# Gated cross-attention kernel: keyed scores as three products of rounded operands, key pairs one iteration ahead, and a new order on four engines

## The chip, the cores and the metric

The kernel runs on one NeuronCore of a Trainium2 chip. The metric is the device time of one execution in microseconds (us). The core has four compute engines that work side by side and wait for one another through semaphores: PE (TensorE, matrix products), DVE (VectorE), ACT (ScalarE) and POOL (GpSimd). SP (SyncE) only issues DMAs, one after the other. SBUF is the on-chip memory, PSUM the eight banks that PE writes.

## The reference, cut to what matters

`x` is 8 batches of 512 rows of 256 numbers, `ctx` 8 batches of 64 keys of 256. There are 16 heads of 16 numbers; keys and values are the same projected tensor. The second half is a feed-forward product in fp8.

```python
z  = layernorm(x)
q  = split_heads(z @ Wq.T + bq)          # 16 heads, 512 queries
k  = split_heads(ctx @ Wq.T + bq)        # 64 keys; the values are the same
s  = where(mask == 0, -1e9, q @ k.T / 4)
a  = softmax(s) @ k
x1 = x + tanh(g_xattn) * (merge(a) @ Wo.T + bo)
u8 = fp8(bf16(layernorm(x1)) / s_in)
y  = bf16(u8 @ fp8(kernel / s_k) * s_in * s_k) + bias
out = x1 + tanh(g_ffn) * y
```

## The kernel before, in words

Each batch is one turn of the work; the eight batches overlap as a software pipeline whose order is written out by hand for every engine. In iteration `i` of the main loop the keyed scores of batch `c = i`, the scores by query of batch `f = i + 1`, the query projection of `g = i + 2`, the layernorm of `h = i + 3`, the output projection of `r = i - 1` and the feed-forward of `t = i - 2` go on side by side. Iterations 0 to 5 stand in the loop; those of c = 6 and c = 7 and the tail are written out behind it.

The scores are made twice. `scores_by_query` (L1155; four tiles of 128 queries, alternating between the two double banks `score0` and `score1`) multiplies a rounded query `q_hi` by rounded keys `k_hi`, only so that DVE's `row_max` (L859) finds the maximum over the keys. `split_max` (L862) writes the negated maximum as two bf16 parts, first a CAST (L867), then a subtraction (L870). PE turns it (`negmax_transpose`, L1182), ACT copies it (`shift_copy`, L635), and `scores_by_key` (L1186) then makes the scores with the keys on the partitions, mask and shift included, for four pairs of heads at a time (m = 0, then m = 1): four bf16 products for the mask (L1198), four fp32 products of 32 rows each of `k_pairs` and `qf` (L1200), four bf16 products for the shift (L1203). ACT's `exp` (L581, four a batch, two head pairs each) follows. Both kinds of scores use the same four banks, so the order around one batch is a ring: keyed scores, exps, scores by query of the next batch, maxima, split, transpose, keyed scores.

The query: `q_project` (L1140) leaves q in `front_ps`; DVE's `q_float` (L854) adds the bias and writes fp32 `qf`; ACT's `q_high` (L576) rounds `qf` to `q_hi`. For batch 0 ACT does both from PSUM (L568, L571). The next use of `front_ps` waits for `q_float`. `key_pairs` (L603, ACT) spreads the keys of a batch over head pairs, late in the iteration before their use.

The way of the softmax denominators: `weigh_values` (L1218) makes the weighed values and denominators in `pv_ps` and `den_ps` for m = 0 and m = 1; ACT copies them (L611, L614); SP moves the denominators together (L351); DVE's `reciprocals` (L883) inverts them; SP stores the result in DRAM (L364), issues four copies of weighed values (L358) and reads the reciprocals back, spread (L370); POOL's `attend` (L442, two instructions) multiplies. PE's `out_project` (L1259) follows in two halves, DVE's `residual` (L906) and `second_stats` (L967, L972), POOL's `second_deviation` (L482 to L488), ACT's `second_norm` (L543), and so on to `output` (L917) on DVE. POOL's order in an iteration is: second_deviation(t, 1), first_deviation(h), mask_bias (L415), attend, block_keys (L435, which makes `k_hi`), add_output_bias (L452, one instruction of 1024 numbers a partition), second_deviation(r, 0).

## Time and profile before

| what | us |
|---|---|
| median of three runs | 178.95 |
| lowest and highest | 178.54, 179.13 |
| profiled execution, its own time | 178.55 |
| its span | 176.6 |
| outside the span | 1.95 |
| DVE's CAST (L867) ends, iterations 1 to 6 | 55.38, 72.96, 90.62, 108.39, 125.46, 142.51 |

The last line is how this text marks the iterations: X(i) is the moment at which the CAST in the split of batch i + 1 ends, so X(1) is 55.38 and X(6) is 142.51. Times in the rows are us from the start of the span. A row of the timeline says start, duration, engine, line, operation, output<-inputs, shape and count; a bracket at its end says how long the engine was idle before it and for whom it waited. Rows that are merged (x2, x4) give the time from the start of the first to the end of the last.

### The profile page before, as it was taken

Reading aid. Unit: us, or ns where it says so; the run is one execution under the profiler, and the core shown is the slowest. Engines: PE = TensorE matmul, PEld = TensorE weight load, DVE = VectorE, ACT = ScalarE, POOL = GpSimd, SP = SyncE. Lnnn points to the kernel's source line nnn. Section 1 sums busy time; section 2 is a strip of 40 time slices with the busy share of each in tenths; the row PEclk is TensorE's granted clock in tenths of the full one; section 3 lists DMA queues with packets and bytes.
Section 4 is the critical chain, followed back from the end, with each engine's and each line's share of the span. In section 5 each row is a group of like instructions: output and inputs, shape, how many; then the busy total and the mean of one; then the engine's idle time right before and its main releaser. Section 6 shows DMA issues by size and latency. Waiting matters only on the chain.

```text
span 176.6 us, 3657 instructions
## 1 busy us (share of the span) xinstructions
PE 157.7 (89%) x1173; PEld 88.8 (50%) x1174; DVE 139.9 (79%) x295; ACT 129.9 (74%) x225; POOL 99.3 (56%) x138
## 2 busy tenths in 40 slices
PE   7988799989988989999999999999999889999830
PEld 2535432554456435853585358535853545378510
DVE  2655987877999919996999699749968897458994
ACT  2049799695875699969996999699579937862770
POOL 1748085923685688458944895459356914254600
PEclk9999999999999999999999999999999999999995
DMA  5976990012501174116512661164117412600046
GB/s 156 274 210 202 382 312 20 4 25 45 172 17 36 36 149 95 33 43 175 185 33 44 156 209 33 36 153 152 33 38 168 138 37 59 203 15 0 0 144 216
DMA packets 23250, 19.59 MB, mean 111 GB/s; under 512 B 9792, under 2 KB 19520, under 8 KB 23232
## 3 DMA queue, kind: packets, MB, share of 16 engines
q1 hardware_dynamic: 23232, 19.37, 38.7%
q8 instruction: 10, 0.16, 0.4%
q14 instruction: 8, 0.07, 0.1%
HBM read 11.56 MB, written 4.42 MB: 91 GB/s over the span
## 4 chain that ended last, share of the span: by engine, by line
PE 52%; DVE 26%; issue 8%; ACT 8%; POOL 2%; DMA 2%; ACTq 0%; DVEq 0%; POOLq 0%
DVE negmax L859 9%; PE front_ps L1140 9%; PE score L1200 8%; ACT probs L581 5%; PE score L1198 4%; PE score L1169 3%; PE den_ps L1259 3%; PE pv_ps L1259 3%; DVE negmax_b L867 2%; DVE z_lo L876 2%; PE pv_ps L1218 2%; PE score L1175 2%; PE score L1203 2%; PE rear_ps L1283 2%; DVE x_all L961 2%
## 5 line engine op out<-in xcount | busy, mean ns | idle before, releaser
L859 DVE TENSOR_REDUCE negmax<-score 128x16 f32<-128x1024 f32 x32 | 37.7, 1219 | 13.3 <-PE score L1175 13.3
L581 ACT ACTIVATE probs<-score 128x1024 f32<-128x1024 f32 x32 | 30.9, 1017 | 5.0 <-PE score L1203 4.8
L442 POOL TENSOR_TENSOR att<-rden_wide,pv 128x512 f32<-128x512 f32 x14 | 17.6, 1279 | 6.6 <-DMA rden_wide<-rden_scratch 6.4
L452 POOL TENSOR_TENSOR x_all<-x_all,bo_tg 128x1024 f32<-128x1024 f32 x8 | 19.0, 2370 | 0.0
L1175 PE MATMUL score<-k_hi,q_hi 64*128 64x256 f32 x128 | 18.6, 370 | 0.0
L1200 PE MATMUL score<-qf,k_pairs 32*128 32x512 f32 x128 | 18.2, 640 | 0.0
L415 POOL TENSOR_SCALAR mbias<-mask_ti 128x512 bf16<-128x512 int32 x8 | 15.8, 1980 | 3.6 <-PE score L1203 3.2
L482 POOL TENSOR_SCALAR vare<-mv 128x2 f32<-128x2 f32 x12 | 2.8, 230 | 26.5 <-DVE mv L972 26.5
L1169 PE MATMUL score<-cb,mbias 64*128 64x512 bf16 x64 | 12.5, 384 | 3.6 <-DVE negmax L859 1.6
L1218 PE MATMUL pv_ps<-probs,v_ones 64*32 64x512 f32 x112 | 15.2, 600 | 0.5 <-ACT weighed L614 0.5
L1218 PE MATMUL den_ps<-probs,v_ones 64*32 64x512 f32 x112 | 15.2, 601 | 0.0
L543 ACT ACTIVATE u<-x_all,minus_mean,rstd 128x256 bf16<-128x256 f32 x24 | 13.1, 594 | 2.6 <-POOL minus_mean L488 2.3
L854 DVE TENSOR_SCALAR qf<-front_ps,bq 128x512 f32<-128x512 f32 x14 | 10.2, 732 | 5.5 <-PE front_ps L1140 5.5
L535 ACT ACTIVATE z<-x_all,minus_mean,rstd 128x256 f32<-128x256 f32 x28 | 14.5, 592 | 0.0
L842 DVE BATCH_NORM_STATS2 stats<-x_all 128x6 f32<-128x256 f32 x32 | 11.1, 410 | 4.1 <-DMA x_all<-in_x_dram 4.1
L576 ACT ACTIVATE q_hi<-qf 128x512 fp32r<-128x512 f32 x14 | 8.8, 626 | 7.0 <-DVE qf L854 7.0
L419 POOL TENSOR_SCALAR vare<-mv 128x4 f32<-128x4 f32 x8 | 2.2, 278 | 19.9 <-DVE mv L847 19.6
L1175 PEld LDWEIGHTS score<-k_hi,q_hi 64*128 64x128 f32 x128 | 12.7, 190 | 0.6
L1169 PEld LDWEIGHTS score<-cb,mbias 64*128 64x128 bf16 x64 | 3.4, 92 | 18.3 <-issue 17.0
L640 ACT ACTIVATE y<-rear_ps,sc 128x512 bf16<-128x512 f32 x12 | 8.2, 682 | 5.4 <-PE rear_ps L1283 5.4
L1198 PE MATMUL score<-mbias,cb 64*128 64x512 bf16 x64 | 10.4, 382 | 1.2 <-ACT probs L581 0.4
L1140 PE MATMUL front_ps<-z_hi,wq_hi 128*128 128x512 f32 x24 | 10.7, 447 | 0.2 <-DVE z_lo L876 0.2
(186 smaller groups left out, 390.9 us busy)
## 6 DMA issues: line engine op xcount, KB each, us to landing
rden_wide<-rden_scratch SPq DMA_DIRECT2D x14, 256.0 KB
out_dram<-x_all SPq DMA_DIRECT2D x6, 512.0 KB, 3.5
mask_ti<-in_mask_t_dram SPq DMA_DIRECT2D x16, 128.0 KB, 3.7
x_all<-in_x_dram SPq DMA_DIRECT2D x1, 2048.0 KB, 12.3
pv<-weighed SPq DMA_DIRECT2D x56, 32.0 KB, 2.0
x_all<-in_x_dram SPq DMA_DIRECT2D x3, 512.0 KB, 7.9
out_dram<-x_all SPq DMA_DIRECT2D x4, 256.0 KB, 2.1
x_all<-in_x_dram SPq DMA_DIRECT2D x2, 256.0 KB, 2.8
```

Source lines behind the costliest of these rows:

```text
L415: pool.tensor_scalar(mbias[p][:], mask_ti[p][:], 0.0, MASKED, ALU.is_equal, ALU.mult).then_inc(mt_ready, 1)
L442: pool.tensor_tensor(att[:, m], rden_wide[:, m], pv[r % 2][:, m], ALU.mult).then_inc(att_ready, 1)
L452: pool.tensor_tensor(x_all[:, f], x_all[:, f], bo_tg[:].unsqueeze(1).broadcast_to((P, TILES, D)), ALU.add).then_inc(xres_ready, 1)
L535: ins = nc.scalar.activation(z[:, n], x_all[:, e, n], ACT.Identity, bias=minus_mean[:, n:n + 1], scale=rstd[:, n:n + 1])
L581: nc.scalar.activation(probs[:, 2 * g:2 * g + 2], score[g % 2][:, :].rearrange("p (a s) -> p a s", a=2), ACT.Exp, scale=float(DK) ** -0.5) ...
L859: nc.vector.tensor_reduce(negmax[:, n], score[n % 2][:, :].rearrange("p (h j) -> p h j", h=H), AX_X, ALU.max, negate=True).then_inc(max_do ...
L1140: ins = mm(dst[:, :], a[:, k, m * P:(m + 1) * P], b[:, k], start=(n == 0), stop=(n == len(steps) - 1))
L1169: mm(score[t % 2][:, g * S:(g + 1) * S], mbias[p][rows, q_cols], key_ident[rows].unsqueeze(1).broadcast_to((64, 4, P)), start=True, stop=F ...
L1175: ins = mm(dst, q_hi[rows, m, q_cols], k_hi[p][rows, m].rearrange("p i j -> p (i j)"), start=False, stop=(m == 1))
L1198: mm(dst[j], key_ident[rows], mbias[p][rows], start=True, stop=False)
L1200: mm(dst[j], k_pairs[p][pairs[j], m].rearrange("p h j -> p (h j)"), qf[p][pairs[j], m], start=False, stop=False)
L1218: ins = mm((pv_ps, den_ps)[q][32 * j:32 * j + 32, :], v_ones[c % 2][rows, pair], probs[rows, pair], start=True, stop=True)
```

## The change

- `scores_by_key`: instead of four fp32 products it makes twelve of rounded operands (fp32r): keys `kp_hi` by `q_hi`, `kp_hi` by `q_lo`, `kp_lo` by `q_hi`, in three waves of four.
- The query: ACT's `q_high` now rounds straight from PSUM, with the bias. DVE's `q_low` takes the place of `q_float`: it writes `q_lo` = q + bias - `q_hi`, after `q_high`, also for batch 0. ACT's fp32 copies for batch 0 go. `front_ps` is free after `q_low`.
- Keys: ACT's `key_pairs` writes `kp_hi` and stands one iteration ahead; two new POOL instructions a batch (`key_pairs_low`, 256 numbers a partition each) make `kp_lo`, at the head of POOL's iteration. In iteration 0 they stand ahead of `add_output_bias`, which there gets a wait for the split of batch 1.
- DVE's order: `second_stats(r, 0)` ahead of `reciprocals`; `output` ahead of `q_low(f, 1)`; in the tail `output(5, 0)` is earlier, `add_bias(5, 1)` and `output(5, 1)` stand ahead of `last_second_norm(1)`.
- PE's order: `weigh_values(c, 1)` ahead of `scores_by_query(f, 2)`; in the tail three filler products after each of the last two transposes.

```diff
-                for j in range(PAIRS_PER_HALF):
-                    mm(dst[j], k_pairs[p][pairs[j], m].rearrange("p h j -> p (h j)"), qf[p][pairs[j], m], start=False,
-                       stop=False)
+                for keys, queries in ((kp_hi, q_hi), (kp_hi, q_lo), (kp_lo, q_hi)):
+                    if keys is kp_lo:
+                        wait(pe, kplo_ready, c + 1)
+                    for j in range(PAIRS_PER_HALF):
+                        mm(dst[j], keys[p][pairs[j], m].rearrange("p h j -> p (h j)"), queries[p][pairs[j], m], start=False,
+                           stop=False)
...
             def q_high(f, m):
-                wait(act, qf_ready, 2 * f + m + 1)
-                wait(act, a_done, 4 * f)
-                nc.scalar.activation(q_hi[:, m], qf[f % 2][:, m], ACT.Copy).then_inc(qhi_ready, 1)
+                wait(act, q_done, 2 * f + m + 1)
+                wait(act, b_done, 4 * f - 4)
+                nc.scalar.activation(q_hi[f % 2][:, m], front_ps[:, :], ACT.Identity, bias=bq[:, m:m + 1]).then_inc(qhi_ready, 1)
...
+            def q_low(f, m):
+                wait(dve, qhi_ready, 2 * f + m + 1)
+                src = first_q[m] if f == 0 else front_ps
+                nc.vector.scalar_tensor_tensor(q_lo[f % 2][:, m], src[:, :], bq[:, m:m + 1],
+                                               q_hi[f % 2][:, m].bitcast(F32), ALU.add, ALU.subtract).then_inc(qlo_ready, 1)
...
+            def key_pairs_low(f):
+                wait(pool, kpairs_ready, f + 1)
+                wait(pool, b_done, 4 * f - 4)
+                wait(pool, kplo_ready, f)
+                shape = (P, HALVES, 2, KEYS)
+                pool.tensor_tensor(kp_rest[:], kT[:, :, f, 0].unsqueeze(2).broadcast_to(shape), kp_hi[f % 2][:].bitcast(F32),
+                                   ALU.subtract).then_inc(kprest_done, 1)
+                wait(pool, kprest_done, f + 1)
+                pool.tensor_tensor(kp_lo[f % 2][:], kp_rest[:], own_in_pair.unsqueeze(1).unsqueeze(3).broadcast_to(shape),
+                                   ALU.mult).then_inc(kplo_ready, 1)
...
+                if i > 0:
+                    key_pairs_low(f)
...
+                if i == 0:
+                    key_pairs_low(f)
+                    wait(pool, nm_ready, f + 1)
...
                 if has(r):
                     residual(r, 0)
+                    second_stats(r, 0)
                 reciprocals(c)
-                if has(r):
-                    second_stats(r, 0)
-                q_float(g, 0)
+                q_low(g, 0)
...
                 scores_by_query(f, 1)
+                weigh_values(c, 1)
                 scores_by_query(f, 2)
-                weigh_values(c, 1)
                 scores_by_query(f, 3)
```

DVE, iteration 4, from the CAST of the split to the query's half m = 0 of batch 6. Before:

```order
L867 CAST negmax_b<-negmax 128x16x16
L870 TENSOR_TENSOR negmax_b<-negmax,negmax_b 128x16x16
L906 SCALAR_TENSOR_TENSOR x_all<-pv_ps,tgate,x_all 128x512
L883 RECIPROCAL rden_rows<-den_rows 128x64
L967 BN_STATS stats<-x_all 128x6 x2
L972 BN_AGGR mv<-stats 128x2 x2
L854 TENSOR_SCALAR qf<-front_ps,bq 128x512
```

DVE at the same place in the changed kernel:

```order
L881 CAST negmax_b<-negmax 128x16x16
L884 TENSOR_TENSOR negmax_b<-negmax,negmax_b 128x16x16
L920 SCALAR_TENSOR_TENSOR x_all<-pv_ps,tgate,x_all 128x512
L981 BN_STATS stats<-x_all 128x6 x2
L986 BN_AGGR mv<-stats 128x2 x2
L897 RECIPROCAL rden_rows<-den_rows 128x64
L868 SCALAR_TENSOR_TENSOR q_lo<-front_ps,bq,q_hi 128x512
```

The reciprocals moved behind the four statistics instructions, and the last one reads `q_hi` as well.

POOL, from the end of one iteration into the next (iterations 2 to 4 alike; add_output_bias, second_deviation of the newer batch, second_deviation of the older one). Before:

```order
L452 TENSOR_TENSOR x_all<-x_all,bo_tg 128x1024
L482 TENSOR_SCALAR vare<-mv 128x2
L484 TENSOR_TENSOR rstd<-vare,minus_half 128x2
L486 TENSOR_TENSOR minus_mean<-mv,rstd 128x2
L488 TENSOR_SCALAR minus_mean<-minus_mean 128x2
L482 TENSOR_SCALAR vare<-mv 128x2
```

POOL at the same place in the changed kernel:

```order
L465 TENSOR_TENSOR x_all<-x_all,bo_tg 128x1024
L495 TENSOR_SCALAR vare<-mv 128x2
L497 TENSOR_TENSOR rstd<-vare,minus_half 128x2
L499 TENSOR_TENSOR minus_mean<-mv,rstd 128x2
L501 TENSOR_SCALAR minus_mean<-minus_mean 128x2
L445 TENSOR_TENSOR kp_rest<-kT,kp_hi 128x256
L448 TENSOR_TENSOR kp_lo<-kp_rest,cf 128x256
L495 TENSOR_SCALAR vare<-mv 128x2
```

Two instructions came in between the two second_deviations; add_output_bias keeps its place.

## Rows read from the trace of the kernel before

**Rows 1.** Page, part 1: each engine's busy us, share of span, instructions.

```profile
PE 157.7 (89%) x1173; PEld 88.8 (50%) x1174; DVE 139.9 (79%) x295; ACT 129.9 (74%) x225; POOL 99.3 (56%) x138
```

**Rows 2.** Timeline, DVE, iteration 4, after the maxima of batch 5.

```profile
107.21 1.18 DVE L867 CAST negmax_b<-negmax 128x256 bf16<-128x256 f32 x1
108.42 0.42 DVE L870 TENSOR_TENSOR negmax_b<-negmax,negmax_b 128x256 bf16<-128x256 f32 x1
108.77 0.74 DVE L906 SCALAR_TENSOR_TENSOR x_all<-pv_ps,tgate,x_all 128x512 f32<-128x512 f32 x1
109.43 0.54 DVE L883 RECIPROCAL rden_rows<-den_rows 128x64 f32<-128x64 f32 x1
109.89 0.69 DVE L967 BATCH_NORM_STATS2 stats<-x_all 128x6 f32<-128x256 f32 x2
110.61 0.25 DVE L972 BATCH_NORM_AGGREGATE mv<-stats 128x2 f32<-128x6 f32 x2
```

**Rows 3.** Timeline, POOL's add_output_bias and DVE's CAST, iterations 4, 5 and 6.

```profile
105.87 2.37 POOL L452 TENSOR_TENSOR x_all<-x_all,bo_tg 128x1024 f32<-128x1024 f32 x1
...
124.87 0.59 DVE L867 CAST negmax_b<-negmax 128x256 bf16<-128x256 f32 x1
...
139.26 2.38 POOL L452 TENSOR_TENSOR x_all<-x_all,bo_tg 128x1024 f32<-128x1024 f32 x1
...
142.22 0.29 DVE L867 CAST negmax_b<-negmax 128x256 bf16<-128x256 f32 x1
```

**Rows 4.** Timeline, DVE's reciprocals and the attend that follows each, iterations 1 and 5.

```profile
56.42 0.54 DVE L883 RECIPROCAL rden_rows<-den_rows 128x64 f32<-128x64 f32 x1
...
66.98 2.52 POOL L442 TENSOR_TENSOR att<-rden_wide,pv 128x512 f32<-128x512 f32 x2 [0.57 <-DMA rden_wide<-rden_scratch]
...
126.50 0.54 DVE L883 RECIPROCAL rden_rows<-den_rows 128x64 f32<-128x64 f32 x1
...
136.80 2.50 POOL L442 TENSOR_TENSOR att<-rden_wide,pv 128x512 f32<-128x512 f32 x2 [1.50 <-DMA rden_wide<-rden_scratch]
```

**Rows 5.** Timeline, POOL: the attend that follows the reciprocals of rows 2.

```profile
119.48 2.51 POOL L442 TENSOR_TENSOR att<-rden_wide,pv 128x512 f32<-128x512 f32 x2
```

**Rows 6.** Timeline, PE, one scores_by_key and the projection behind it, iteration 4.

```profile
94.34 1.14 PE L1200 MATMUL score<-qf,k_pairs 32*128 32x512 f32 x8
95.30 0.39 PE L1203 MATMUL score<-shift,cb 32*128 32x512 bf16 x4
95.62 0.50 PE L1140 MATMUL front_ps<-z_hi,wq_hi 128*128 128x512 f32 x1
95.96 0.40 PE L1140 MATMUL front_ps<-z_hi,wq_lo 128*128 128x512 f32 x1
96.20 0.39 PE L1140 MATMUL front_ps<-z_lo,wq_hi 128*128 128x512 f32 x1
```

**Rows 7.** Timeline, ACT, iteration 5: layernorm of x1, then exp.

```profile
115.62 1.09 ACT L543 ACTIVATE u<-x_all,minus_mean,rstd 128x256 bf16<-128x256 f32 x2
...
117.29 1.94 ACT L581 ACTIVATE probs<-score 128x1024 f32<-128x1024 f32 x2
```

**Rows 8.** Timeline, POOL: second_deviation(t, 1) opens iteration 4.

```profile
96.31 0.22 POOL L482 TENSOR_SCALAR vare<-mv 128x2 f32<-128x2 f32 x1 [1.39 <-DVE mv L972]
```

**Rows 9.** Groups by line and shape: busy us, mean ns, idle before.

```profile
L435 POOL TENSOR_TENSOR k_hi<-kT,cf 128x512 fp32r<-128x512 f32 x8 | 8.5, 1060 | 0.2
```

**Rows 10.** Timeline, iteration 0: PE's mask products of two scores_by_query, POOL's later attend.

```profile
32.16 0.39 PE L1169 MATMUL score<-cb,mbias 64*128 64x512 bf16 x2
...
33.05 0.39 PE L1169 MATMUL score<-cb,mbias 64*128 64x512 bf16 x2 [0.27 <-DVE negmax L859]
...
49.37 2.52 POOL L442 TENSOR_TENSOR att<-rden_wide,pv 128x512 f32<-128x512 f32 x2 [1.49 <-DMA rden_wide<-rden_scratch]
```

**Rows 11.** Timeline, DVE, the tail.

```profile
167.18 0.74 DVE L917 SCALAR_TENSOR_TENSOR x_all<-yb,tgate,x_all 128x512 f32<-128x512 bf16 x1
167.84 0.42 DVE L911 TENSOR_TENSOR yb<-y,bias_b 128x512 bf16<-128x512 bf16 x1
```

More of the change, by code:

```diff
@@ L497, in _ @@
             mask_bias_by_key(1)
+            key_pairs_low(0)
             first_deviation(2)
@@ L703, in _ @@
                 if i == 0:
+                    q_high(1, 0)
                     first_norm(2)
@@ L711, in _ @@
                 if i == 0:
-                    q_high(1, 0)
                     q_high(1, 1)
@@ L980, in _ @@
             first_stats(1)
+            q_low(0, 0)
+            q_low(0, 1)
             row_max(0, 0)
@@ L993, in _ @@
                 if i == 0:
-                    q_float(1, 0)
+                    q_low(1, 0)
                 if has(h):
                     first_stats(h)
-                q_float(f, 1)
                 if has(t - 1):
@@ L1003, in _ @@
                     prepare_ffn(2)
+                q_low(f, 1)
                 row_max(f, 0)
@@ L1028, in _ @@
             c, f, r, t = B - 2, B - 1, B - 3, B - 4
-            q_float(f, 1)
             output(t - 1, 0)
             output(t - 1, 1)
+            q_low(f, 1)
             row_max(f, 0)
@@ L1055, in _ @@
             add_bias(t, 0)
+            output(t, 0)
             late_residual(0, 0)
@@ L1064, in _ @@
             last_second_norm(0)
-            output(t, 0)
             add_bias(t, 1)
+            output(t, 1)
             last_second_norm(1)
-            output(t, 1)
             late_add_bias(0, 0)
@@ L1120, in z_transpose @@
                 else:
-                    wait(pe, qf_ready, 2 * f)
+                    wait(pe, qlo_ready, 2 * f)
                 for t in range(TILES):
@@ L1132, in q_project @@
                 if f > 0 and m == 1:
-                    wait(pe, qf_ready, 2 * f + 1)
+                    wait(pe, qlo_ready, 2 * f + 1)
                 dst = first_q[m] if f == 0 else front_ps
@@ L1174, in scores_by_query @@
                         dst = score[t % 2][:, g * S + m * 256:g * S + (m + 1) * 256]
-                        ins = mm(dst, q_hi[rows, m, q_cols], k_hi[p][rows, m].rearrange("p i j -> p (i j)"), start=False,
+                        ins = mm(dst, q_hi[p][rows, m, q_cols], k_hi[p][rows, m].rearrange("p i j -> p (i j)"), start=False,
                                  stop=(m == 1))
@@ L1327, in late_ffn_project, with keep_clock @@
                 ins.then_inc(late_ffn_done[n], 1)
-            def keep_clock():
-                wait(pe, vblk_ready, 2)
-                for n in range(7):
-                    mm(rear_ps[:, :], warm[:, 0:P], warm[:], start=True, stop=True)
+            def keep_clock(bank, count):
+                for n in range(count):
+                    mm(bank, warm[:, 0:P], warm[:], start=True, stop=True)
             pe.wait_ge(warm_ready, 1)
@@ L1378, in _ @@
                 if i == 0:
-                    keep_clock()
+                    wait(pe, vblk_ready, 2)
+                    keep_clock(rear, 7)
                     negmax_transpose(f)
@@ L1427, in _ @@
             late_u_transpose(1, 0)
+            keep_clock(front, 3)
             late_ffn_project(1, 0)
             late_u_transpose(1, 1)
+            keep_clock(front, 3)
             late_ffn_project(1, 1)
```

36 lines of the change are left out of this document (14 added, 22 removed).

## The prediction

> **What bounds the kernel now.** I read the page's busy shares first: PE leads with 89% [rows 1], so fewer PE cycles look like the gain. The chain of waits and then the timelines of each engine say otherwise for most of the loop: between iterations 2 and 5 the same period of 17.1 to 17.8 us (the ends of the CAST in the table) comes out on PE, on DVE and on POOL, and the question is which ring is the tightest.
>
> Look at DVE behind the maxima: the CAST of 256 numbers takes 1.18 us [rows 2], while the same instruction takes 0.29 us in iteration 6 [rows 3]. It ends at 108.39, 0.15 us after POOL's add_output_bias ends (105.87 + 2.37 = 108.24); in iteration 5 it takes 0.59. In iteration 6 add_output_bias ends at 141.64, the CAST starts at 142.22 and is short [rows 3]. So the CAST cannot run beside add_output_bias: POOL, not the maxima, sets when the split ends. X(i) is that end.
>
> POOL's place has two possible reasons. One is its own chain, which runs from second_deviation(t, 1) at 96.31 [rows 8] without a gap to 108.24. The other is DMA: attend waits for the reciprocals to come back. From the end of the reciprocals to attend it took 66.98 - 56.96 = 10.02 us in iteration 1 and 136.80 - 127.04 = 9.76 in iteration 5, both with attend idle for the DMA [rows 4]; in iteration 4 at most 119.48 - 109.97 = 9.51, with no idle time in front of attend [rows 2, 5]. From attend to the end of the CAST it is 125.46 - 119.48 = 5.98 us [rows 3, 5], and from there to the end of the reciprocals 109.97 - 108.39 = 1.58 [rows 2]. So this ring costs 1.58 + 9.6 + 5.98 = 17.2 us, half a microsecond under the period of 17.7 that POOL's own chain gives (108.39 - 90.62 = 17.77).
>
> **The change, part by part.**
>
> Three products. The fp32 products hold PE 95.30 - 94.34 = 0.96 us. No row shows three waves of rounded 32-row products. The nearest are the projection's, also rounded: 95.96 - 95.62 = 0.34 us for the first, where the weights are not loaded yet, then 0.24 each [rows 6]: 0.34 + 2 x 0.24 = 0.82, a gain of 0.14 to 0.16 per call; I take 0.15. Bounds: every wave pays 0.34, 1.02 in all, a loss of 0.06; or 0.24 each, 0.72, a gain of 0.24. Sixteen calls give 2.4 us of PE time (from a loss of 1 to a gain of 3.8), but in the loop it lies beside other work: exp(c, 2) starts at 117.29, behind the layernorm that starts at 115.62 [rows 7] when POOL has its factors, and those hang on DVE and POOL. Only the two calls of batch 7, where neither DVE's older outputs nor POOL stand in front of the exps, are on the path: 2 x 0.15 = 0.3.
>
> The Trainium skill ("TensorE: Matmul & The Clock Gate", Part 3: Packing small matmuls) says that a weight load overlaps with running products only when their row groups differ, and each wave reuses the row groups of the one before. By that rule the three waves would cost the upper bound of 1.02, and the kernel would be 0.4 us slower than I forecast; the projection's rows, in one row group, speak against it.
>
> The query. ACT's q_high waits for PE instead of DVE; DVE pays q_low, one PSUM and one SBUF operand like the residual of the same size (0.74), for q_float of about the same length: nothing. q_low(g, 0) now waits for ACT's shift_copy and q_high behind the transpose. DVE comes to it 2.5 us after X (110.86 - 108.39), enough for a short transpose and two short ACT instructions: hidden; I allow 0.3 if PE is late.
>
> Key pairs. On POOL two instructions of 256 numbers: block_keys takes 1060 ns for 512 [rows 9], so about 0.6 each, 1.3 with the wait between them (bounds 1.1 and 2.2). They stand ahead of second_deviation(t, 1), where POOL was idle 1.39 us [rows 8], and the earlier statistics below widen this to about 2.2. Hidden; at the upper bound still nearly so. If not, what is over goes into POOL's chain. On ACT the pair instructions leave the place ahead of shift_copy and fill a wait for POOL: nothing.
>
> weigh_values(c, 1) earlier. It waits for ACT's copies of the first half, so PE stands a little and hands over the third tile about 0.4 us late to DVE; DVE would feel it, were the CAST not blocked anyway: nothing in iterations 1 to 5. In iteration 0 it helps: it starts behind the tile of 32.16, not behind that of 33.05 [rows 10], 0.9 us sooner, so the denominators leave sooner, and attend, which waited for them until 49.37, starts 0.8 us sooner: X(1) = 54.6 instead of 55.38. Bounds 0 and 0.9; POOL's added wait in iteration 0 lies in idle time.
>
> The statistics ahead of the reciprocals. This is the largest term. It delays the reciprocals by the statistics, 110.86 - 109.97 = 0.89 us (from 109.89 to 110.86, less 0.08 of overlap) [rows 2]. Behind them wait SP's store, the four copies and the spread that stand in SP's queue, attend, add_output_bias, and so the next CAST. The DMA ring becomes 17.16 + 0.89 = 18.05 us, longer than POOL's chain of 17.7. What it gives, factors for ACT 0.9 us sooner and so an earlier exp(c, 0), ends at the blocked CAST.
>
> The sum. X(1) = 54.6, then 18.05 each: 72.6, 90.7, 108.7, 126.8, against 72.96, 90.62, 108.39, 125.46: first 0.3 ahead, at last 1.3 behind. In iteration 6 attend starts at 126.8 + 2.47 + 9.6 = 138.9, two attends (2.46) and add_output_bias (2.38) later, with the 0.15, X(6) = 143.9 against 142.51. I carry + 1.35. The keyed scores of batch 7 give back 0.3. In the tail output(5, 0) moves into a gap and norm(1) keeps its start, while the outputs behind it lose one slot: 167.84 - 167.18 = 0.66 us [rows 11]. PE's fillers follow its last transposes, where it waits for others anyway: nothing. Together 1.35 - 0.3 - 0.66 = + 0.4: 178.55 becomes 178.95 by the profiled execution's own time. The median lies 0.4 above that execution; on it the forecast is **179.3**, which a measurement of this kernel (0.3%, or 0.54 us) can't tell from no change.
>
> **The rivals.**
>
> Slower: the DMA trip gets longer. The transposed load of `u` is issued by ACT's layernorm, whose time does not move, so its many small packets now meet the spread of the reciprocals for 0.9 us more. For: the trip was 10.02 us in iteration 1. Against: at most 9.51 in iteration 4. With 9.9 us the five trips add 1.5: + 1.9, 180.8. It decides above 9.65 us a trip.
>
> Faster: the trip is short. With 9.1 us POOL's chain of 17.7 bounds the loop again, X(5) is about 125.2, the CAST of iteration 6 ends 0.9 sooner than before: - 0.9 - 0.3 - 0.66 = - 1.9, 177.1. For: the bound of 9.51; against: both measured trips.
>
> Faster: the CAST starts first. In iteration 1 it would start about 53.0 and add_output_bias at 52.1. If DMA is 1 us later or the maxima are that much sooner, the CAST runs in 0.29 us, ahead of the blocker, and the ring of iteration 1 loses 1.6 us: about - 1.1, 177.9. The Trainium skill ("SBUF — State Buffer", Who interferes with whom) says that of two such instructions the one that issues first blocks the other for its whole length; rows 3 agree for one order and show no case of the other.
>
> Nothing happens: PE is the bound after all and each call counts. Then 2.4 + 0.66 = 3 us, 175.9. Against it speaks the CAST's length.
>
> **How the numbers follow.** Forecast (within 0.3%) 0.30; long trip, or the key pairs in POOL's way, 0.34; short trip 0.20; CAST first 0.10; PE the bound 0.06. So faster 0.36, same 0.30, slower 0.34. The likeliest single trip length gives 179.3. The range from 177.0 to 181.0 takes in the short and the long trip and leaves out PE as the bound and trips over 10 us.
>
> **What would show it.** Right: L1217 holds PE about 0.8 us a call, yet the CASTs still end 0.15 us after L465, and their distance is about 18.0; attend is idle for the DMA in iterations 2 to 5, which before it was not in 2 to 4; the tail's last DVE stretch is 0.66 shorter. Wrong: a CAST of 0.29 us in iterations 1 to 5; attend without idle time; key_pairs_low running into second_deviation(t, 1).

## The result, and the profile after

| | us |
|---|---|
| before, median of 4 runs | 178.98 |
| changed, median of 4 runs (lowest, highest) | 182.68 (181.71, 183.58) |
| ratio, 95% interval | 1.0214 [1.0186, 1.0243] |
| forecast | 179.3, 177.0 to 181.0 |

The kernel became 3.7 us slower, and the prediction was wrong: outside its range, where it had "no change" as the likeliest case. The profiled execution took 183.58 us (span 181.8), the slowest of the four, so the rows below carry 5.0 us over the profiled execution of before, 1.3 of which the median doesn't have. Ratios, here and below, leave out the few executions in a slower state that any kernel can fall into.

X(i), the end of the split's CAST, shows where the time goes:

| i | 1 | 2 | 3 | 4 | 5 | 6 | X(6) to the end of the span |
|---|---|---|---|---|---|---|---|
| before | 55.38 | 72.96 | 90.62 | 108.39 | 125.46 | 142.51 | 34.1 |
| forecast | 54.6 | 72.6 | 90.7 | 108.7 | 126.8 | 143.9 | 0.96 less |
| measured | 55.08 | 73.04 | 91.53 | 110.01 | 128.43 | 148.58 | 33.2, 0.9 less |

Up to X(3) and in the tail the forecast held within 0.9 us. What it missed lies between X(3) and X(6), 3.85 us in all, most of it in the last period, which took 20.15 us against 17.1.

The page of the changed kernel, parts 1 and 2 (busy us and share; the granted clock of PE in tenths, 40 slices):

```profile
PE 158.2 (87%) x1242; PEld 92.3 (51%) x1244; DVE 140.5 (77%) x297; ACT 128.9 (71%) x223; POOL 113.8 (63%) x154
...
PEclk9999999999999999999999999999999699999997
```

PE is busy as long as before [rows 1] although its products got cheaper. POOL has 14.5 us more, 10.8 of them the key pairs. And one slice inside the loop, at 141 to 145 us, ran at a lower clock (the last slice, behind the work, is low before the change too).

DVE, iteration 4 (answers to [rows 2, 3]), and further rows to 134 us:

```profile
108.83 1.18 DVE L881 CAST negmax_b<-negmax 128x256 bf16<-128x256 f32 x1
...
110.39 0.74 DVE L920 SCALAR_TENSOR_TENSOR x_all<-pv_ps,tgate,x_all 128x512 f32<-128x512 f32 x1
111.16 0.75 DVE L981 BATCH_NORM_STATS2 stats<-x_all 128x6 f32<-128x256 f32 x2
111.95 0.25 DVE L986 BATCH_NORM_AGGREGATE mv<-stats 128x2 f32<-128x6 f32 x2
112.12 0.52 DVE L897 RECIPROCAL rden_rows<-den_rows 128x64 f32<-128x64 f32 x1
112.66 0.75 DVE L868 SCALAR_TENSOR_TENSOR q_lo<-front_ps,bq,q_hi 128x512 fp32r<-128x512 f32 x1
...
115.72 1.38 DVE L931 SCALAR_TENSOR_TENSOR x_all<-yb,tgate,x_all 128x512 f32<-128x512 bf16 x2
...
128.15 0.28 DVE L881 CAST negmax_b<-negmax 128x256 bf16<-128x256 f32 x1
...
131.76 0.75 DVE L868 SCALAR_TENSOR_TENSOR q_lo<-front_ps,bq,q_hi 128x512 fp32r<-128x512 f32 x1 [0.70 <-ACT q_hi L592]
132.43 1.72 DVE L925 TENSOR_TENSOR yb<-y,bias_b 128x512 bf16<-128x512 bf16 x2
```

The reciprocals end 112.64 - 110.01 = 2.63 us after X(4) instead of 1.58. The CAST of iteration 5 takes 0.28: there the maxima are late, not POOL. Behind X(5) q_low waits 0.70 for ACT, and add_bias behind it takes 1.72 us instead of 0.75.

POOL (answers to [rows 3, 4, 5]); L455 is attend, L465 add_output_bias, L445 and L448 the key pairs, L495 and L497 second_deviation(t, 1):

```profile
104.02 2.52 POOL L455 TENSOR_TENSOR att<-rden_wide,pv 128x512 f32<-128x512 f32 x2 [0.22 <-DMA rden_wide<-rden_scratch]
...
107.49 2.37 POOL L465 TENSOR_TENSOR x_all<-x_all,bo_tg 128x1024 f32<-128x1024 f32 x1
...
114.13 0.73 POOL L445 TENSOR_TENSOR kp_rest<-kT,kp_hi 128x256 f32<-128x256 f32 x1
114.94 0.61 POOL L448 TENSOR_TENSOR kp_lo<-kp_rest,cf 128x256 fp32r<-128x256 f32 x1
115.89 0.63 POOL L495 TENSOR_SCALAR vare<-mv 128x2 f32<-128x2 f32 x1 [0.34 <-DVE mv L986]
116.60 1.07 POOL L497 TENSOR_TENSOR rstd<-vare,minus_half 128x2 f32<-128x2 f32 x1
...
121.89 1.27 POOL L455 TENSOR_TENSOR att<-rden_wide,pv 128x512 f32<-128x512 f32 x1 [1.05 <-DMA rden_wide<-rden_scratch]
...
132.39 0.73 POOL L445 TENSOR_TENSOR kp_rest<-kT,kp_hi 128x256 f32<-128x256 f32 x1
133.19 0.67 POOL L448 TENSOR_TENSOR kp_lo<-kp_rest,cf 128x256 fp32r<-128x256 f32 x1
```

The attends ahead of X(4), X(5) and X(6) now wait for their DMA (0.22, 1.05 and 0.28 us), the one ahead of X(3) does not; the forecast had all four of them wait. The rows nobody had forecast are 115.89 and 116.60: before, the first small instruction took 0.22 us [rows 8] and the second one 0.72:

```profile
96.61 0.72 POOL L484 TENSOR_TENSOR rstd<-vare,minus_half 128x2 f32<-128x2 f32 x1
```

Now they take 0.63 and 1.07 us, in just the time in which DVE's output (115.72 to 117.10) runs. And add_bias (132.43 to 134.15) takes 0.97 us too long in just the time of the key pairs (132.39 to 133.86).

ACT (answers to [rows 7]) and PE (to [rows 6]), then the windows view from 138 to 146 us (length; busy us and instructions of PE, PEld, DVE, ACT, POOL; granted clock; DMA share; GB/s), of the changed kernel and of the kernel before:

```profile
118.30 1.09 ACT L562 ACTIVATE u<-x_all,minus_mean,rstd 128x256 bf16<-128x256 f32 x2 [1.19 <-POOL minus_mean L501]
...
119.87 1.92 ACT L597 ACTIVATE probs<-score 128x1024 f32<-128x1024 f32 x2
...
138.38 1.09 ACT L562 ACTIVATE u<-x_all,minus_mean,rstd 128x256 bf16<-128x256 f32 x2 [2.44 <-POOL minus_mean L501]
...
139.95 1.92 ACT L597 ACTIVATE probs<-score 128x1024 f32<-128x1024 f32 x2
```

```profile
113.66 0.50 PE L1217 MATMUL score<-q_hi,kp_hi 32*128 32x512 f32 x4
114.00 0.40 PE L1217 MATMUL score<-q_lo,kp_hi 32*128 32x512 f32 x4
114.23 0.40 PE L1217 MATMUL score<-q_hi,kp_lo 32*128 32x512 f32 x4
114.47 0.39 PE L1220 MATMUL score<-shift,cb 32*128 32x512 bf16 x4
...
141.10 0.39 PE L1184 MATMUL score<-cb,mbias 64*128 64x512 bf16 x2 [2.56 <-ACT probs L597]
...
143.09 1.03 PE L1235 MATMUL pv_ps<-probs,v_ones 64*32 64x512 f32 x1
```

```profile
138.00:146.00 8.00, 5.08 (x54) 2.25 (x40) 3.31 (x4) 6.86 (x12) 7.38 (x6) 0.79 0.49 133
```

```profile
138.00:146.00 8.00, 7.01 (x64) 3.86 (x64) 7.19 (x15) 4.75 (x10) 4.03 (x5) 1.00 0.24 68
```

These rows show a second ring beside the one through attend, which the forecast had passed over. From X it runs through DVE's residual(r, 1) and second_stats(r, 1), POOL's second_deviation(t, 1), ACT's second_norm(t, 1), exp(c, 2) behind it in ACT's queue, PE's scores by query, the maxima, and the next CAST. Its first part, X to exp(c, 2), was 8.9 us in iteration 5 before (117.29 - 108.39) and is 9.86 now; in iteration 6 it was 9.51 and is 11.52. In iteration 6 PE also stands idle for 2.56 us, and then the granted clock falls from 2.4 to 1.2 GHz (0.79 of the full clock on average over the window; a weigh_values product takes 1.03 us instead of 0.61). From exp(6, 2) to X(6) it takes 8.63 us instead of 7.54.

### The profile page after: what moved, and what is told of

Same layout as the page of the kernel before. It is cut to its first block, busy times and chain, and to the rows that moved or that the text cites. A ratio compares the mean times of both kernels' runs of the same rounds, so it can differ in the third digit from the quotient of the medians.

```text
span 181.8 us, 3813 instructions
## 1 busy us (share of the span) xinstructions
PE 158.2 (87%) x1242; PEld 92.3 (51%) x1244; DVE 140.5 (77%) x297; ACT 128.9 (71%) x223; POOL 113.8 (63%) x154
## 4 chain that ended last, share of the span: by engine, by line
PE 32%; DVE 27%; ACT 15%; issue 15%; POOL 7%; DMA 2%; ACTq 0%; POOLq 0%; DVEq 0%
ACT probs L597 6%; DVE negmax L873 5%; PE pv_ps L1235 4%; PE front_ps L1155 3%; POOL rstd L497 3%; DVE x_all L920 3%; PE score L1217 2%; PE score L1184 2%; DVE yb L925 2%; DVE negmax_b L881 2%; ACT q_hi L592 2%; PE pv_ps L1276 2%; DVE stats L981 2%; DVE z_lo L890 2%; PE score L1190 2%
## 5 line engine op out<-in xcount | busy, mean ns | idle before, releaser
L455 POOL TENSOR_TENSOR att<-rden_wide,pv 128x512 f32<-128x512 f32 x14 | 17.5, 1275 | 5.9 <-DMA rden_wide<-rden_scratch 5.8
L868 DVE SCALAR_TENSOR_TENSOR q_lo<-front_ps,bq,q_hi 128x512 fp32r<-128x512 f32 x14 | 10.4, 743 | 13.3 <-ACT q_hi L592 13.2
L465 POOL TENSOR_TENSOR x_all<-x_all,bo_tg 128x1024 f32<-128x1024 f32 x8 | 19.0, 2371 | 2.2 <-DVE negmax_b L884 2.2
L1235 PE MATMUL pv_ps<-probs,v_ones 64*32 64x512 f32 x112 | 16.0, 632 | 3.9 <-ACT weighed L630 3.9
L495 POOL TENSOR_SCALAR vare<-mv 128x2 f32<-128x2 f32 x12 | 3.6, 296 | 23.9 <-DVE mv L986 23.9
L1235 PE MATMUL den_ps<-probs,v_ones 64*32 64x512 f32 x112 | 16.1, 634 | 0.0
L554 ACT ACTIVATE z<-x_all,minus_mean,rstd 128x256 f32<-128x256 f32 x28 | 14.5, 594 | 0.0
L421 POOL TENSOR_SCALAR vare<-mv 128x4 f32<-128x4 f32 x8 | 3.4, 424 | 13.1 <-DVE mv L862 12.9
L592 ACT ACTIVATE q_hi<-front_ps,bq 128x512 fp32r<-128x512 f32 x14 | 9.5, 677 | 1.3 <-PE front_ps L1155 1.3
L497 POOL TENSOR_TENSOR rstd<-vare,minus_half 128x2 f32<-128x2 f32 x12 | 9.7, 810 | 1.0
```

Of the source, the lines that this page charges most:

```text
L455: pool.tensor_tensor(att[:, m], rden_wide[:, m], pv[r % 2][:, m], ALU.mult).then_inc(att_ready, 1)
L465: pool.tensor_tensor(x_all[:, f], x_all[:, f], bo_tg[:].unsqueeze(1).broadcast_to((P, TILES, D)), ALU.add).then_inc(xres_ready, 1)
L497: pool.tensor_tensor(dev, vare2[:, half], minus_half[:, half], ALU.pow).then_inc(rstd2_done, 1)
L554: ins = nc.scalar.activation(z[:, n], x_all[:, e, n], ACT.Identity, bias=minus_mean[:, n:n + 1], scale=rstd[:, n:n + 1])
L592: nc.scalar.activation(q_hi[f % 2][:, m], front_ps[:, :], ACT.Identity, bias=bq[:, m:m + 1]).then_inc(qhi_ready, 1)
L1235: ins = mm((pv_ps, den_ps)[q][32 * j:32 * j + 32, :], v_ones[c % 2][rows, pair], probs[rows, pair], start=True, stop=True)
```

## The experiments

All ratios are to the kernel before, which was run again beside each group (medians 178.76 to 179.02), with their 95% interval. Theory D is that of the forecast: the late reciprocals lengthen the DMA ring. The rival says that the second ring, or the new operations themselves, are the loss.

| run | what it is | median us | ratio |
|---|---|---|---|
| a_rec | changed, reciprocals first again | 183.36 | 1.0253 [1.0231, 1.0274] |
| a_out | changed, output behind q_low again | 181.44 | 1.0140 [1.0114, 1.0166] |
| a_wv | changed, third tile first again | 182.92 | 1.0200 [1.0158, 1.0242] |
| a_order | changed, all three undone | 184.12 | 1.0296 [1.0260, 1.0331] |
| o_q | a_order, q_low behind add_bias | 178.39 | 0.9966 [0.9942, 0.9989] |
| o_kplo | a_order, no key pairs on POOL | 180.33 | 1.0068 [1.0044, 1.0092] |
| a_exp | changed, exps ahead of the norm | 187.55 | 1.0470 [1.0425, 1.0514] |
| b_rec | before, statistics first | 182.23 | 1.0184 [1.0151, 1.0217] |
| b_out | before, output first | 180.68 | 1.0117 [1.0088, 1.0147] |
| b_wv | before, weigh_values(c, 1) earlier | 179.58 | 1.0056 [1.0036, 1.0076] |
| b_tail | before, DVE's new tail | 178.26 | 0.9994 [0.9967, 1.0021] |
| a_fill | changed, PE kept busy in iteration 6 | 182.19 | 1.0204 [1.0168, 1.0239] |
| a_rec_q | a_rec, q_low behind add_bias | 180.13 | 1.0078 [1.0050, 1.0105] |
| o_q_rec | o_q, statistics first | 180.60 | 1.0092 [1.0063, 1.0120] |
| a_q | changed, q_low behind add_bias | 181.15 | 1.0131 [1.0106, 1.0156] |
| b_ab | before, add_output_bias behind the split | 177.37 | 0.9909 [0.9875, 0.9943] |
| o_q_ab | o_q, the same | 176.78 | 0.9896 [0.9862, 0.9930] |
| best | o_q_ab, key pairs behind block_keys | 176.87 | 0.9885 [0.9863, 0.9906] |

### Undoing the orders in the changed kernel

a_rec, in DVE's program:

```diff
                 residual(r, 0)
-                second_stats(r, 0)
             reciprocals(c)
+            if has(r):
+                second_stats(r, 0)
             q_low(g, 0)
```

> The changed kernel with one part undone: in the loop DVE's reciprocals stand ahead of second_stats(r, 0) again. Theory D (DMA ring): in the changed kernel reciprocals end 2.63 us after the split's CAST (112.64 - 110.01) instead of 1.58, the trip to attend takes 9.87 and attend to CAST 5.99, 18.5 a period; without the 1.05 us attend starts earlier in iterations 4 to 6, and X(6) falls by about 3 us, the time by 2.5 to 3 us (about 180). Rival P (collisions): what sets the pace is POOL's own chain, lengthened by key_pairs_low and by small instructions that DVE's output blocks; then attend does not start earlier, its idle time for the DMA turns into none, and the time falls by under 0.8 us.

Measured: not faster than the changed kernel, so theory D alone does not explain the loss. The attend ahead of X(4) did lose its wait (104.16, without idle time), but the time did not move: X(4) is 110.14.

a_out (the same in the loop, and in the iteration behind it):

```diff
-            output(t - 1, 0)
-            output(t - 1, 1)
             q_low(f, 1)
+            output(t - 1, 0)
+            output(t - 1, 1)
```

> The changed kernel with one part undone: DVE's output(t-1) stands behind q_low(f, 1) again. Theory D: output's place only shifts POOL's small instructions, which have 0.2 to 1 us of slack before attend's DMA; only iterations 5 and 6, where second_norm(t, 1) holds exp(c, 2), gain: about 0.7 to 1.5 us in all. Rival P: output runs beside second_deviation or first_deviation in every iteration (vare 0.63 instead of 0.22, rstd 1.07 instead of 0.72: 0.75 us each time), so 5 x 0.75 = 3.7 us come back, the time near the one before (179). Against both: output now waits behind q_low, which waits for ACT, and then delays the maxima: slower than the changed kernel.

1.2 us back, which is within what theory D gave the second ring (0.7 to 1.5) and far from rival P's 3.7: X(6) is 145.90, and no slice of the clock inside the loop is low.

a_wv, in PE's program:

```diff
         scores_by_query(f, 1)
-        weigh_values(c, 1)
         scores_by_query(f, 2)
+        weigh_values(c, 1)
```

> The changed kernel with one part undone: in the loop PE makes weigh_values(c, 1) behind scores_by_query(f, 2) again. Theory D: the third maximum starts 0.6 us sooner (its idle time behind the second one goes), but the CAST behind it is blocked by add_output_bias in iterations 1 to 4: nothing there; iteration 5, whose CAST is free in the changed kernel, gains up to 0.6, and iteration 0 loses up to 0.3. Together the same within 0.5 us. Rival W (the maxima are the ring): 0.6 us in each of six iterations, 3 us faster.

Within the intervals the same. a_order undoes all three:

> All three order changes of the loop undone (reciprocals first, output behind q_low, weigh_values(c, 1) behind the third tile); three products, q_low behind q_high, key pairs one iteration ahead and the tail stay. If the orders alone make the loss, this is at or below the kernel before: 178.3 (178.95 less 0.66 for the tail), with theory D most of it from the reciprocals. Rival K (the key pairs on POOL and q_low's wait for ACT cost by themselves): it stays 1 to 2 us above the kernel before.

All orders undone has the highest median of the four, 5.3 us over the kernel before (its interval touches that of a_rec). So the new operations cost more than the orders, and the orders cover a part of that. Its DVE and its POOL timeline show what:

```profile
112.88 0.75 DVE L868 SCALAR_TENSOR_TENSOR q_lo<-front_ps,bq,q_hi 128x512 fp32r<-128x512 f32 x1 [0.89 <-ACT q_hi L592]
113.55 1.29 DVE L925 TENSOR_TENSOR yb<-y,bias_b 128x512 bf16<-128x512 bf16 x2
...
115.54 0.75 DVE L981 BATCH_NORM_STATS2 stats<-x_all 128x6 f32<-128x256 f32 x2
```

```profile
113.67 0.89 POOL L445 TENSOR_TENSOR kp_rest<-kT,kp_hi 128x256 f32<-128x256 f32 x1
114.64 0.68 POOL L448 TENSOR_TENSOR kp_lo<-kp_rest,cf 128x256 fp32r<-128x256 f32 x1
```

q_low stands idle for 0.89 us, which moves add_bias onto the key pairs (+ 0.54); the second statistics end 7.1 us after X, 1.5 later than in the kernel before.

### What the new operations cost

o_q is a_order with this edit:

```diff
-            q_low(g, 0)
             if has(t):
                 add_bias(t, 0)
                 add_bias(t, 1)
+            q_low(g, 0)
```

> a_order (184.1) with one edit: DVE's q_low(g, 0) stands behind add_bias(t, 0) and add_bias(t, 1). Theory Q (the head of the second statistics): in a_order q_low(g, 0) waits 0.89 us for ACT's q_high, which puts add_bias where POOL's key_pairs_low runs and blocks it (1.29 instead of 0.75); second_stats(r, 1), 5.6 us after X in the kernel before, ends 7.1 us after it, and POOL's second_deviation(t, 1), its gapless chain behind it, and ACT's second_norm(t, 1) with exp(c, 2) behind it all start 1.4 us later, every iteration. With the edit 0.9 to 1.4 us a period come back in iterations 2 to 6: 4 to 6 us, so 178 to 180. Rival N (the new products or the key pairs' POOL time themselves cost): at most 1 us comes back.

5.7 us back, and 0.34% faster than the kernel before. Its DVE timeline: add_bias fills the wait and ends before the key pairs begin.

```profile
110.28 0.73 DVE L925 TENSOR_TENSOR yb<-y,bias_b 128x512 bf16<-128x512 bf16 x2
111.25 0.75 DVE L868 SCALAR_TENSOR_TENSOR q_lo<-front_ps,bq,q_hi 128x512 fp32r<-128x512 f32 x1 [0.24 <-ACT q_hi L592]
```

o_kplo:

```diff
-            if i > 0:
-                key_pairs_low(f)
...
+            for p in range(2):
+                pool.memset(kp_lo[p][:].bitcast(F32), 0.0).then_inc(kplo_ready, 1)
...
-                        wait(pe, kplo_ready, c + 1)
+                        wait(pe, kplo_ready, 2)
```

> a_order with one thing left out: POOL doesn't make the rests of the key pairs; they are set to zero once at the start (so the third product adds nothing to the scores, but takes its time on PE as before). Theory Q: add_bias falls from 1.29 to 0.75 and 0.54 us a period come back, the 0.89 us wait of q_low stays: 2.5 to 3 us faster than a_order, 181 to 181.5. Rival N (the key pairs' 1.4 us on POOL are the loss): all 5 us come back, 179.

3.8 us back, between theory Q's 3 and rival N's 5. DVE's add_bias takes 0.75 us in every iteration, where in a_order it took 1.29, 1.29 and 1.72: that is 2.05 us. In a_order the key pairs held second_deviation(t, 1) in iteration 1 only; behind them it waited for DVE in the others (0.33, 1.35, 1.35 and 2.10 us). a_order's trace has the slice of low clock and o_kplo's has none, which may be part of the rest; that is not shown.

a_exp takes second_norm(t, 1) out of the exps' way:

```diff
-            second_norm(t, 1)
             q_high(f, 1)
             exp(c, 2)
             exp(c, 3)
+            second_norm(t, 1)
```

> The changed kernel with ACT's exp(c, 2), exp(c, 3) ahead of second_norm(t, 1) in the loop and behind it. Theory Q: in iterations 5 and 6 exp(c, 2) had its scores at 118.7 and 137.5 and started at 119.87 and 139.95, held by second_norm(t, 1), which waits for POOL; iteration 6 also lost about 1 us to PE at half clock behind its wait of 2.56 us. With the edit up to 1.1 and 2.4 us come back, and the clock stays up; the layernorm lands 2 us later and u_quantise holds weighed_copy(c, 1), which gives some of it back: 179.5 to 181.5. Rival D (attend's DMA sets iterations 5 and 6): nothing comes back, 182.7.

4.9 us slower, a miss of both theories (the same edit is made in the loop). The layernorm ends 3 us later, u_quantise then waits 1.22 us for the transposed load (at 108.88), and behind it stand the copies that free PE's weigh_values and feed the denominators. That the norm holds exp(c, 2) is not disproved by this, only that it can't be moved for nothing.

### One part at a time on the kernel before

b_rec moves second_stats(r, 0) ahead of reciprocals(c), the reverse of a_rec's edit.

> The kernel before with one part of the change: second_stats(r, 0) ahead of reciprocals. The forecast carried 1.35 us for this (a DMA ring of 18.05 us against a POOL chain of 17.7). Theory D: + 0.9 to + 1.8 us over the kernel before. Theory Q: POOL's chain in the kernel before has 0.9 to 1 us of slack behind the landing (83.57 against attend at 84.63, 101.64 against 102.39), and the statistics are sooner by 0.4: within 0.5 us in iterations 2 to 4, at most + 0.9 from iterations 1, 5 and 6.

3.3 us by the ratio, more than theory D asked. POOL's attend ahead of X(5) and X(6):

```profile
122.62 2.52 POOL L442 TENSOR_TENSOR att<-rden_wide,pv 128x512 f32<-128x512 f32 x2 [1.81 <-DMA rden_wide<-rden_scratch]
...
140.78 2.50 POOL L442 TENSOR_TENSOR att<-rden_wide,pv 128x512 f32<-128x512 f32 x2 [2.54 <-DMA rden_wide<-rden_scratch]
```

The DMA ring is real. X(2) to X(5) is 18.24 a period, against 18.05 forecast and 17.5 before; its X(6) is 145.75, 3.2 over before.

Its iteration 1 shows the rival "the CAST starts first", and what became of it:

```profile
53.31 2.43 POOL L452 TENSOR_TENSOR x_all<-x_all,bo_tg 128x1024 f32<-128x1024 f32 x1
```

```profile
53.14 0.36 DVE L867 CAST negmax_b<-negmax 128x256 bf16<-128x256 f32 x1
53.54 2.49 DVE L870 TENSOR_TENSOR negmax_b<-negmax,negmax_b 128x256 bf16<-128x256 f32 x1
```

The CAST ends at 53.50, 1.9 us sooner than before, but the subtraction behind it, the other half of the split, is blocked in its place: 2.49 us instead of 0.43. The split ends at 56.03, 0.2 us later than before. So a CAST ahead of add_output_bias is worth nothing when the subtraction then meets it, and X(1) is not the end of the split there.

b_out moves output(t - 1) ahead of q_float(f, 1), b_wv weigh_values(c, 1) ahead of scores_by_query(f, 2), b_tail takes over DVE's tail.

> The kernel before with one part of the change: DVE's output(t - 1) ahead of q_float(f, 1). Theory Q: output (two SBUF operands) now runs in the same moment as POOL's small instructions of second_deviation(t, 1) or first_deviation(h) and one blocks the other, 0.75 us each time as in the changed kernel; where it falls on second_deviation(t, 1) (iterations 5 and 6, without first_deviation) second_norm and exp(c, 2) are late by as much: + 1 to + 2.5 us over the kernel before. The forecast held this order for free: within 0.3 us.

2.1 us. DVE's output and POOL's second_deviation(t, 1) in iteration 5:

```profile
114.85 1.38 DVE L917 SCALAR_TENSOR_TENSOR x_all<-yb,tgate,x_all 128x512 f32<-128x512 bf16 x2
```

```profile
115.02 0.63 POOL L482 TENSOR_SCALAR vare<-mv 128x2 f32<-128x2 f32 x1 [1.38 <-DVE mv L972]
115.73 1.07 POOL L484 TENSOR_TENSOR rstd<-vare,minus_half 128x2 f32<-128x2 f32 x1
```

The same 0.63 and 1.07 as in the changed kernel: it is the order that does it, not the new operations.

> The kernel before with weigh_values(c, 1) ahead of scores_by_query(f, 2) alone. The forecast: - 0.8 us (X(1) comes 0.8 sooner through an earlier attend in iteration 0), and nothing in the others, since the CAST is blocked anyway. Theory Q: the gain at X(1) is lost by X(2), since what sets X(2) starts from the reciprocals and the second statistics; the third maximum is 0.7 us late where the CAST is free: 0 to + 1 us.

1.0 us slower. X(1) comes 0.5 us sooner (forecast 0.8) and X(2) 0.6 sooner, but the third maximum waits for PE, and from X(2) to X(5) the CAST is free or nearly so: the maxima set the period, at 18.0 us, and X(5) is 0.8 later than before:

```profile
105.14 2.36 DVE L859 TENSOR_REDUCE negmax<-score 128x16 f32<-128x1024 f32 x2 [0.62 <-PE score L1175]
...
108.01 0.28 DVE L867 CAST negmax_b<-negmax 128x256 bf16<-128x256 f32 x1
```

> The kernel before with DVE's new tail order alone (without PE's three filler products). The forecast: - 0.66 us (one slot of DVE's last stretch), ratio 0.9963. Rival: output(5, 0) pushes a residual behind it, the time stays within 0.2 us.

No difference that can be told. DVE's last stretch is 0.5 us shorter (166.87 to 173.83), but output(5, 0) pushes the stretch before it back by as much.

### The clock, and the parts together

a_fill repeats the eight products of weigh_values(6, 0) three times:

```diff
-            weigh_values(c, 0)
+            weigh_values(c, 0, 3)
             scores_by_query(f, 0)
...
-                for j in range(PAIRS_PER_HALF):
+                for j in list(range(PAIRS_PER_HALF)) * times:
```

> The changed kernel, with PE making the eight products of weigh_values(6, 0) three times over with the same result, so that it does not stand idle between 138.5 and 141.1 us; no engine waits for less or more. Theory C (the clock is a term of its own): in the profiled run of the changed kernel the products from 142.0 to 145 us ran at half clock (the same weigh_values took 1.06 us a wave instead of 0.61), and X(6) came 8.63 us after exp(6, 2) instead of 7.55; with PE busy the clock stays at its full level, X(6) comes 1 to 1.3 us sooner and the time is 181.3 to 181.8, with less spread than 181.7 to 183.6. Rival: the half clock lies beside the maxima and costs nothing: 182.7.

In its place the clock is a term: exp(6, 2) to X(6) takes 7.53 us instead of 8.63, at full clock:

```profile
138.00:146.00 8.00, 7.55 (x104) 3.86 (x101) 4.76 (x5) 7.67 (x13) 6.23 (x4) 1.00 0.64 160
```

The median fell by 0.5 us, the ratio by only 0.1%, and the intervals overlap; that the 1.1 us reaches the median is not shown. The next three combine what was found.

> The changed kernel with two edits: reciprocals ahead of second_stats(r, 0) again, and q_low(g, 0) behind the two add_bias. Output ahead of q_low(f, 1) and weigh_values(c, 1) ahead of the third tile stay. Theory Q: in a_rec the 1.05 us saved on the reciprocals was lost to q_low's wait for ACT and to POOL's key pairs; without both, what remains over the kernel before is output's place (+ 2.1 alone) and weigh_values (+ 0.8 alone), less 0.5: 180 to 181.5. Rival M (the moves don't add up, each ring hides the other): 182 or more, as in a_rec (183.4).

> o_q (178.4) with one part of the change put back: second_stats(r, 0) ahead of reciprocals. Theory D: the DMA ring of 2.63 + 9.6 + 5.99 = 18.2 us against o_q's period of 17.5: + 3 us as on the kernel before, 181 to 182, with attend idle for its DMA in iterations 3 to 6. Rival Q alone (the place of the statistics doesn't matter in the changed kernel, as a_rec seemed to say): 178.4.

> The changed kernel with one edit: q_low(g, 0) behind add_bias(t, 0) and add_bias(t, 1). In the changed kernel the statistics ahead of the reciprocals already cover most of q_low's wait for ACT (it starts 2.65 us after X, with 0 to 0.7 us of idle time), so this edit alone gives little: 0 to 1 us, 181.7 to 182.7; the DMA ring (18.2 to 18.5 us a period) stays. Rival: q_low's wait is the loss in every variant, then 179 to 180.5.

a_rec_q takes 180.13, 3.2 us less than a_rec and 1.0 less than a_q: with q_low out of the way the reciprocals' old place does pay. So a_rec had failed to help because q_low's wait for ACT, no longer covered by the statistics, took the place of the DMA ring. o_q_rec puts the statistics first into an otherwise mended kernel: 2.2 us slower than o_q, with attend idle for its DMA for 2.25 and 2.33 us ahead of X(5) and X(6) (in a profiled execution that took 182.44 us, the highest of its runs). So theory D holds there too. a_q gives 1.5 us, more than expected: q_low's wait behind X(5) and the block of add_bias go (X(6) 146.08 instead of 148.58), although its clock falls to the lower level too, from 141.4 to 144.6 us.

### Taking the blocker away

b_ab, in POOL's program; o_q_ab has the same wait:

```diff
             if i < B - 2:
+                wait(pool, nm_ready, f + 1)
                 add_output_bias(i)
```

> The kernel before, with POOL's add_output_bias waiting in every iteration of the loop until the split of the next batch is done (the wait that the change adds in iteration 0 alone). The CAST is then not blocked and takes 0.29 us, and attend no longer stands ahead of the split: X follows from exp(c, 2) alone, 8.9 us after X and 7.9 to 8.2 before the next X, a period of about 17 instead of 17.5. Against it second_deviation(r, 0) behind it starts 0.3 us later. Expected: - 1 to - 3 us, 176 to 178. If the period was never POOL's but that of the exps: no change.

> The same wait put into o_q, the changed kernel with the old orders and q_low(g, 0) behind the two add_bias. Expected: less than in b_ab, since exp(c, 2) comes 9.2 us after X there: 0 to - 2 us, 176.5 to 178.4. Key pairs, which stand behind second_deviation(r, 0), are 0.3 us later too and may block the second add_bias: then no gain.

0.9% and 1.0% faster than the kernel before. Every CAST of o_q_ab takes 0.27 to 0.30 us. The profiled execution of b_ab was the highest of its runs, with a low clock at 53 to 58 us, where PE had waited 2.16 us for attend; its trace doesn't size the gain. In that of o_q_ab X(6) is only 0.4 us earlier than before; which later step gives the rest stays open.

best also moves the key pairs of iterations 1 to 5:

```diff
-            if i > 0:
+            if i == B - 2:
                 key_pairs_low(f)
...
             if i < B - 2:
+                key_pairs_low(f)
                 wait(pool, nm_ready, f + 1)
                 add_output_bias(i)
```

> o_q_ab (176.8) with POOL's key_pairs_low(f) of iterations 1 to 5 behind block_keys(g), where POOL stands idle for 2.7 us until the split, instead of ahead of second_deviation(t, 1). If the key pairs cost by blocking add_bias (1.17 us instead of 0.75 for the two) and by holding second_deviation(t, 1), 0.2 to 0.6 us a period come back: 174.5 to 176.5. If the pair's two instructions run into the split's CAST there: no gain.

176.87: 1.15% [0.94, 1.37] faster than the kernel before and 3.2% faster than the changed kernel, but not told apart from o_q_ab. POOL in iteration 4 and the CAST beside it:

```profile
104.48 0.72 POOL L445 TENSOR_TENSOR kp_rest<-kT,kp_hi 128x256 f32<-128x256 f32 x1
105.27 0.61 POOL L448 TENSOR_TENSOR kp_lo<-kp_rest,cf 128x256 fp32r<-128x256 f32 x1
107.25 2.40 POOL L465 TENSOR_TENSOR x_all<-x_all,bo_tg 128x1024 f32<-128x1024 f32 x1 [1.37 <-DVE negmax_b L883]
```

```profile
106.44 0.28 DVE L880 CAST negmax_b<-negmax 128x256 bf16<-128x256 f32 x1
...
109.10 1.17 DVE L924 TENSOR_TENSOR yb<-y,bias_b 128x512 bf16<-128x512 bf16 x2
```

add_bias is still blocked (1.17), now by add_output_bias, until 109.65: what the new place of the key pairs could have given there is taken by it.

## Why the prediction was wrong

**The bound: right about the blocker, wrong about the rings.** "The CAST cannot run beside add_output_bias: POOL ... sets when the split ends" was right for iterations 1 to 4, in both kernels, and b_ab and o_q_ab, where the CAST is free, are faster. What failed is the conclusion that the ring through attend is the only one that counts. The ring through exp(c, 2) was as tight: in b_wv 0.6 us on it was enough to set the period, and in iterations 5 and 6 of the changed kernel it decides. The forecast waved it away in one clause ("ends at the blocked CAST"). Nor was "POOL's own chain" of 17.7 us POOL's alone: it starts with second_deviation(t, 1) at 96.31, which waits for DVE's second statistics [rows 8], 5.6 us after X(3). Whatever DVE does longer ahead of these lengthens POOL's chain and the exps' ring by as much.

**The products.** 0.82 us was the forecast for three waves, 114.47 - 113.66 = 0.81 is measured; the start of the second and third wave comes 0.34 and 0.23 us after the one before. By the rule of the Trainium skill ("TensorE: Matmul & The Clock Gate", Part 3: Packing small matmuls) that a load overlaps running products only when their row groups differ, the forecast had a bound of 1.02; the measurement decides against it. The two exps of batch 7 start 0.17 and 0.16 us sooner after their predecessors, together the 0.3 of the forecast.

**The query: sized at nothing, and the first step that failed.** "DVE comes to it 2.5 us after X, enough for a short transpose and two short ACT instructions." The margin was not there. In the changed kernel ACT's q_high ends 2.6 us after X(4), just in time, and 3.3 us after X(5), where q_low stands idle for 0.70 us. In a_order, with the statistics in their old place, it ends 3.3 us after X(4), and q_low stands idle for 0.89 us with the second statistics behind it. Moving it behind add_bias gave 5.7 us in a_order and 1.5 in the changed kernel.

**The key pairs: the place was right, the cover wrong.** They take 1.43 us against 1.3, in POOL's idle time, of which 0.34 stays (115.89). But they run beside DVE's add_bias, and block it: by 0.54 us in a_order, by 0.97 behind X(5) in the changed kernel. The forecast asked only who waits for POOL.

**Older outputs ahead of q_low: not priced at all.** Alone 2.1 us, through 0.75 us of block on second_deviation(t, 1) or, in iterations 3 and 4, on first_deviation (0.65 and 1.38 us for its first two, 0.24 and 1.04 before). This lengthens POOL's own chain too: ahead of X(3) the reciprocals had landed 0.9 us before attend started, and the period was still 18.49. The Trainium skill ("SBUF — State Buffer", Who interferes with whom), cited in the forecast for the CAST, says that a DVE instruction with two SBUF inputs contends with a GpSimd instruction that reads SBUF, and that the order of issue decides who waits. With rows 115.72, 115.89 and 116.60 the trace agrees; the forecast applied the rule to one pair, and not to the pairs that the change newly puts side by side.

**The statistics: mechanism right, size off.** + 1.35 was carried, 3.3 measured alone. The ring was 2.63 + 9.87 + 5.99 = 18.49 into X(4), where attend waited for it, instead of 18.05: 0.16 from the statistics, which don't overlap the residual any more, and 0.3 from the trip (9.87 us instead of 9.6). The other part is that the forecast netted 0.8 us of an earlier X(1) against it, which b_rec, without the earlier weigh_values, cannot have: its first split ends 0.2 us later than before. In the changed kernel X(1) is 0.3 us sooner and X(2) 0.1 later.

**weigh_values(c, 1).** "Nothing in iterations 1 to 5" with a gain of 0.8 in iteration 0; alone it costs 1.0 us. X(1) did come 0.5 us sooner. The third tile came 0.6 to 0.7 us late instead of 0.4, and the block that was to hide it is only 0.3 to 0.9 us from X(2) to X(5).

**The tail.** 0.66 was forecast; alone it gives nothing. In the changed kernel the part behind X(6) is 0.9 us shorter, 0.3 of it the products; there output(5, 0) does find a gap.

**The clock.** Behind PE's wait of 2.56 us in iteration 6 it fell to its lower level, and exp(6, 2) to X(6) took 1.1 us more in the profiled execution. No step of the forecast had the clock as a term. How much of the 3.7 us of the medians it is stays open.

The parts don't add up: alone they cost 3.3, 2.1 and 1.0 us, and the new operations with the old orders 5.3, together 11.7; the whole change costs 3.8. The statistics ahead of the reciprocals are the cover of q_low's wait, as a_rec and a_rec_q show. That the early outputs are worth something as a filling of the wait for the second q_low is a guess from the rows; no run separates it.

## What to carry to other kernels

Where one ring is bound by a blocked instruction, work out the length of every other ring through the same point before calling work "hidden": here a second one was about half a microsecond shorter, and delays of 0.5 to 1 us each fell on it. Ask also where a chain that seems to be one engine's own gets its first input. When an instruction with two SBUF operands moves on DVE, or one is added on POOL, list what the other engine runs in the same moment, small instructions too. And if a long instruction on POOL ends right before a blocked one on DVE, try letting it wait for that one, until the whole short piece is done, as the subtraction behind the CAST is blocked just as well: here this wait beat everything else, in both kernels.
